# A decoder layer whose attention turns are re-ordered on TensorE, with the outermost key block's relative values summed by Pool

**Profiler page.** One profiled execution on the slowest core, in us unless ns is written; L12 is line 12 of the kernel. 1 busy time (PEld: TensorE's weight loads), 2 busy tenths in 40 slices (PEclk: granted clock), 3 DMA queues, 4 the chain that ended last, 5 costly groups with the idle time before them and its releaser, 6 DMA issues.

```text
span 946.1 us, 22082 instructions
## 1 busy us (share of the span) xinstructions
PE 777.6 (82%) x8502; PEld 547.9 (58%) x8502; DVE 576.2 (61%) x1556; ACT 476.5 (50%) x1296; POOL 137.2 (15%) x239
## 2 busy tenths in 40 slices
PE   4577176898989999789999989999668999999464
PEld 2354043565666666456676666677455777777343
DVE  4334014867858777466767758885385677777222
ACT  2143032766757677456767667774015655655000
POOL 2104000011110112021011110100060012212233
PEclk9889579999999999799999999999799999999687
DMA  9837948047465776897567564521638001000232
GB/s 298 302 134 133 182 145 272 22 117 218 134 200 160 209 218 183 155 200 228 171 205 212 160 195 143 168 59 36 238 89 312 12 36 44 27 31 23 98 97 69
DMA packets 108774, 140.29 MB, mean 148 GB/s; under 512 B 8332, under 2 KB 98093, under 8 KB 107776
## 3 DMA queue, kind: packets, MB, share of 16 engines
q1 hardware_dynamic: 100224, 115.13, 39.0%
q0 software_dynamic: 8448, 23.76, 11.3%
HBM read 81.68 MB, written 59.66 MB: 149 GB/s over the span
## 4 chain that ended last, share of the span: by engine, by line
PE 59%; DVE 9%; issue 5%; DMA 5%; ACT 2%; POOL 1%; POOLq 0%; SPq 0%; DVEq 0%; ACTq 0%
PE ps L1406 11%; PE ps L1448 9%; PE ps L1598 7%; PE ps L1426 7%; PE ps L1564 7%; PE ps L1395 7%; PE ps L1298 3%; DVE far L987 3%; DMA bias<-rel 2%; PE ps L1580 2%; DMA xin<-slots 2%; DVE pT L1004 2%; PE ps L1466 1%; PE ps L1676 1%; ACT rel_out L734 1%
## 5 line engine op out<-in xcount | busy, mean ns | idle before, releaser
L784 ACT ACTIVATE prob<-ps,low 128x384 f32<-128x384 f32 (+7 forms) x256 | 190.9, 751 | 45.9 <-DVE low L991 44.5
L1406 PE MATMUL ps<-idf,prob 128*128 128x128 f32 x1152 | 172.8, 278 | 14.5 <-DVE pT L1004 12.2
L1406 PEld LDWEIGHTS ps<-idf,prob 128*128 128x128 f32 x1152 | 134.0, 143 | 54.3 <-issue 42.7
L797 ACT COPY bandT<-ps 128x384 f32<-128x384 f32 (+2 forms) x192 | 87.3, 455 | 70.9 <-PE ps L1406 68.8
L586 POOL DMA_DIRECT2D q<-qparts x96 | 53.5, 565 | 459.0 <-PE ps L1395 430.0
L987 DVE TENSOR_REDUCE far<-ps 128x1 f32<-128x640 f32 (+4 forms) x160 | 88.9, 556 | 48.6 <-PE ps L1395 32.6
L1395 PE MATMUL ps<-k,q 96*128 96x512 bf16 (+3 forms) x384 | 106.8, 337 | 7.4 <-ACT prob L784 5.9
L991 DVE CUSTOM_DVE_ANT_0 ps<-ps,bias,far 128x384 f32<-128x384 f32 x160 | 100.1, 626 | 5.7
L1448 PE MATMUL ps<-bandT,pvt 128*64 128x64 f32 x2688 | 93.9, 226 | 9.1 <-issue 6.0
L1448 PEld LDWEIGHTS ps<-bandT,pvt 128*64 128x64 f32 x2688 | 85.6, 140 | 20.1 <-issue 19.5
L848 ACT ACTIVATE xp<-ps,xlow 128x77 f32<-128x77 f32 x256 | 78.8, 361 | 31.6 <-DVE xlow L1113 31.6
(11 more groups left out here) (161 smaller groups left out, 1035.4 us busy)
## 6 DMA issues: line engine op xcount, KB each, us to landing
bias<-rel SPq DMA_DIRECT2D x48, 768.0 KB, 6.6
rel<-rel_out SPq DMA_DIRECT2D x56, 512.0 KB, 3.8
q<-qparts POOLq DMA_DIRECT2D x96, 64.0 KB, 4.1
slots<-blank SPq DMA_DIRECT2D x1, 4112.0 KB, 14.4
xin<-slots SPq DMA_DIRECT2D x8, 514.0 KB, 3.5
rel<-border POOLq DMA_DIRECT2D x1, 4096.0 KB, 21.0
bias<-rel SPq DMA_DIRECT2D x8, 512.0 KB, 5.2
pvt<-pvrows POOLq DMA_DIRECT2D x3, 1024.0 KB, 7.4
```

The source lines that it names most:

```text
L784: nc.scalar.activation(probs_of(n, 0, (i + 1) * P), score(n), ACT.Exp, bias=low[:, h % 4:h % 4 + 1], scale=-1.0).then_inc(s_exp, 1)
L797: ins = nc.scalar.copy(to, ps[:, T_BANK + 1, (a - k0) * P:(z - k0) * P].rearrange("p (k n) -> p k n", n=P))
L1406: mm = pe.transpose(ps[:, T_BANK + bank, (kb - k0) * P:(kb - k0 + 1) * P], probs_of(n, kb * P, (kb + 1) * P), idf[:, :])
```

**Old kernel.**

- median of 3 executions: 954.18 us (954.04 to 960.06)
- profiled execution, its own time: 948.1 us
- its span: 946.1 us
- TensorE matmuls busy, share of the span: 777.6 us, 82%
- VectorE: 576.2 us, 61%
- ScalarE: 476.5 us, 50%
- Pool: 137.2 us, 15%
- granted TensorE clock, mean: 0.933 of full speed
- chain of work that ended last: PE 59%, DVE 9%, DMA 5%, issue 5%

**Task.**

```python
b, s, _ = x.shape                                  # 2, 1024
Q, K, V = (proj(Wq), proj(Wk), proj(Wv))
scores = jnp.einsum('bhqd,bhkd->bhqk', Q, K) / SCALE
idx = jnp.clip(r[None, :] - r[:, None], -256, 256) + 256
scores = scores + jnp.einsum('bhqd,qkd->bhqk', Q, pek[idx]) / SCALE
scores = jnp.where(causal[None, None], scores, -jnp.inf)
attn = jax.nn.softmax(scores, axis=-1)
out = jnp.einsum('bhqk,bhkd->bhqd', attn, V)
out = out + jnp.einsum('bhqk,qkd->bhqd', attn, pev[idx])
return out.transpose(0, 2, 1, 3).reshape(b, s, D) @ Wo.T
```

**Patch.** The table of relative values and `rel_values` cover two key blocks instead of three. For turns with three or more key blocks Pool first cuts the outermost block to the keys that are within reach (`affine_select` puts zeros elsewhere) and adds it onto the innermost one, in place, for four heads at a time. The places of the relative terms move; the fold and the turning back stand ahead of a head's transposes, the scores of coming heads behind its values; values of four heads run in two halves at the heads of `VALUES_AT`. In turns with six or more key blocks ScalarE copies both halves of each fourth head, where VectorE copied one.

```diff
@@ -27,6 +27,7 @@
 STACK = len(Q_SLOTS) * HD
 BAND = 3 * P
 ROW = P + BAND
+PV_BLOCKS = 2
...
@@ -298,6 +300,16 @@
                     before = uses[bank_][-1] if uses[bank_] else GROUPS
                     uses[bank_].append(before + (bank_ in [bank for bank, _, _ in banks_of(i_, h_)]))
 
+        def turned_by_act(st, h, bank):
+
+            return bank == 1 or (STEPS[st][1] >= 5 and h % 4 == 3)
+
+        def first_of_quad(st, h, by_act):
+
+            mine = [h_ for h_ in range(h - h % 4, h + 1)
+                    if any(turned_by_act(st, h_, bank) == by_act for bank, _, _ in banks_of(STEPS[st][1], h_))]
+            return mine[0] == h
+
         def transposed(st, h, k0, k1):
 
             i = STEPS[st][1]
@@ -313,8 +325,9 @@
 
 
 
-        PAIR_AT = (4, 5, 7, 8, 10, 11, 13, 14)
-        QUARTER_AT = (3, 6, 9, 12)
+        PAIR_AT = (3, 4, 6, 7, 9, 10, 12, 13)
+        QUARTER_AT = (5, 8, 11, 14)
+        VALUES_AT = (0, 2, 4, 6, 9, 10, 12, 15)
 
...
+        def merges(st, c):
+
+            return sum(i >= 2 for _, i in STEPS[0:st]) * QUADS + c + 1
 
         def rel_from(st):
 
...
@@ -453,11 +470,10 @@
             sp.dma_start(xq_w[:, :, :], xwqT.rearrange("(c p) n -> p c n", p=P)).then_inc(s_xq, 16)
             sp.dma_start(x1[:, GT * 3:GT * 4, 0:D], x_v[3]).then_inc(s_x[3], 16)
             sp.dma_start(xo_w[:, :, :], xwo.rearrange("(c p) n -> p c n", p=P)).then_inc(s_xo, 16)
-            sp.wait_ge(s_set, 2)
-            sp.dma_start(pvrows[0:P, :], border[:, 1, 0:HD]).then_inc(s_pvd, 16)
-            sp.dma_start(pvrows[P + REL:ROW, :], border[:, 1, 0:HD]).then_inc(s_pvd, 16)
             sp.wait_ge(s_pv, 1)
-            sp.dma_start(pvrows[P:P + REL, :].rearrange("(c p) d -> p c d", p=P), pv_in[:, :, :]).then_inc(s_pvd, 16)
+            for n in range(2):
+                sp.dma_start(pvrows[n * REL:(n + 1) * REL, :].rearrange("(c p) d -> p c d", p=P), pv_in[:, :, :]
+                             ).then_inc(s_pvd, 16)
             sp.wait_ge(s_pkp, 4)
             sp.dma_start(pparts.ap().rearrange("t d j -> d t j"), pk_parts[:, :, :]).then_inc(s_pkd, 16)
...
-            pool.wait_ge(s_pvd, 48)
-            for blk in range(3):
+            pool.wait_ge(s_pvd, 32)
+            for blk in range(PV_BLOCKS):
 
                 pool.dma_start(pvt[:, blk, :], bass.AP(tensor=pvrows, offset=blk * P * HD, ap=[[HD, P], [1, P * HD]])
                                ).then_inc(s_pvt, 16)
@@ -616,15 +632,30 @@
             load_k(0, 0, SEQ, 0)
             for k in range(4):
                 pool.wait_ge(s_parts[k], 16 * 4)
+            def merge_ends(st, quads):
+
+                if STEPS[st][1] < 2:
+                    return
+                for c in quads:
+                    pool.wait_ge(s_av, st * QUADS + c + 3)
+                    far_end, near_end = bandT[:, st % 2, 0, 4 * c:4 * c + 4, :], bandT[:, st % 2, 2, 4 * c:4 * c + 4, :]
+                    nc.gpsimd.affine_select(far_end, far_end, pattern=[[0, 4], [-1, P]], compare_op=ALU.is_gt, fill=0.0,
+                                            base=0, channel_multiplier=1).then_inc(s_cut, 1)
+                    pool.wait_ge(s_cut, merges(st, c))
+                    nc.gpsimd.tensor_tensor(near_end, near_end, far_end, ALU.add).then_inc(s_mrg, 1)
+
             for st in range(2, LAST + 1):
+                merge_ends(st - 2, range(QUADS - 1))
                 load_q(st)
+                merge_ends(st - 2, range(QUADS - 1, QUADS))
                 if STEPS[st - 1] == (0, 3):
 
                     load_k(1, SEQ, SEQ + BANK, BANK)
                 if STEPS[st - 2] == (0, 3):
 
                     load_k(2, SEQ + BANK, 2 * SEQ, 0)
-
+            for st in range(LAST - 1, LAST + 1):
+                merge_ends(st, range(QUADS))
 
...
@@ -786,17 +817,18 @@
 
             def copy_t(st, h):
 
+                waited = False
                 for bank, k0, k1 in banks_of(STEPS[st][1], h):
-                    if bank == 1:
-                        act.wait_ge(s_t[1], uses[1][st * HEADS + h])
-
-                        act.wait_ge(s_av, st * QUADS + h // 4 + 1)
-
-                        act.wait_ge(s_rv, 4 * st + 4)
+                    if turned_by_act(st, h, bank):
+                        if not waited and first_of_quad(st, h, True):
+                            act.wait_ge(s_av, st * QUADS + h // 4 + 1)
+                            act.wait_ge(s_rv, 4 * st + 4)
+                            waited = True
+                        act.wait_ge(s_t[bank], uses[bank][st * HEADS + h])
                         for to, a, z in transposed(st, h, k0, k1):
-                            ins = nc.scalar.copy(to, ps[:, T_BANK + 1, (a - k0) * P:(z - k0) * P].rearrange(
+                            ins = nc.scalar.copy(to, ps[:, T_BANK + bank, (a - k0) * P:(z - k0) * P].rearrange(
                                 "p (k n) -> p k n", n=P))
-                        ins.then_inc(s_tc[1], 1)
+                        ins.then_inc(s_tc[bank], 1)
 
             def copy_out(st):
 
@@ -816,9 +848,9 @@
                     for k in range(STAGED):
                         act.wait_ge(s_gu[k], 16 * ((XUNITS - XKV - 1 - k) // STAGED + 1))
                 for h in range(HEADS):
-                    copy_t(st, h)
                     if h in PAIR_AT and st < LAST:
                         rel_copy(st + 1, PAIR_AT.index(h))
+                    copy_t(st, h)
                     for n in issued_at(st * HEADS + h):
                         softmax(n)
                     if h == 2 and st > 0:
@@ -994,12 +1026,11 @@
             def copy_t(st, h):
 
                 for bank, k0, k1 in banks_of(STEPS[st][1], h):
-                    if bank == 0:
+                    if not turned_by_act(st, h, bank):
+                        if first_of_quad(st, h, False):
+                            dve.wait_ge(s_av, st * QUADS + h // 4 + 1)
+                            dve.wait_ge(s_rv, 4 * st + 4)
                         dve.wait_ge(s_t[0], uses[0][st * HEADS + h])
-
-                        dve.wait_ge(s_av, st * QUADS + h // 4 + 1)
-
-                        dve.wait_ge(s_rv, 4 * st + 4)
                         for to, a, z in transposed(st, h, k0, k1):
                             ins = nc.vector.tensor_copy(to, ps[:, T_BANK, (a - k0) * P:(z - k0) * P].rearrange(
                                 "p (k n) -> p k n", n=P))
...
-            def values(st, c, k0, k1):
-
-                if k0 == k1:
-                    return
+            def values(st, c, half_c):
+
                 b, i = STEPS[st]
+                k0, k1 = ((i + 1) * part // 2 for part in (half_c, half_c + 1))
                 for bank in range(2):
                     pe.wait_ge(s_tc[bank], uses[bank][st * HEADS + 4 * c + 3])
                 for kb in range(k0, k1):
@@ -1425,12 +1455,15 @@
                         probs = pT[:, c % 2, k, kb, :] if kb < i - 2 else bandT[:, st % 2, kb + 2 - i, h, :]
                         mm = pe.matmul(ps[32 * k:32 * k + VW, O_BANK, c * P:(c + 1) * P],
                                        values_of(b, kb, h), probs, start=False, stop=False, skip_group_check=True)
-                if k1 == i + 1:
+                if half_c == 1:
                     mm.then_inc(s_av, 1)
 
             def rel_values(st, g):
 
-                first = max(0, 2 - STEPS[st][1])
+                i = STEPS[st][1]
+                first = 0 if i >= 1 else 1
+                if i >= 2 and g == 0:
+                    pe.wait_ge(s_mrg, merges(st, QUADS - 1))
                 if st < LAST:
 
                     pe.wait_ge(s_pick, 4 * st + g + 1)
@@ -1442,13 +1475,13 @@
 
                     pe.wait_ge(s_on, st + 1)
                 for a in range(4):
-                    for blk in range(first, 3):
+                    for blk in range(first, PV_BLOCKS):
                         for e in range(2):
                             q = 8 * (4 * g + a) + 4 * e
                             mm = pe.matmul(ps[64 * e:64 * e + 64, quarter_bank(st, g), a * 64:(a + 1) * 64].rearrange(
                                                "p (h q) -> p h q", q=4),
-                                           pvt[:, blk, (P - 4 - q) * HD:(P - q) * HD], bandT[:, st % 2, blk, :, q:q + 4],
-                                           start=(blk == first), stop=(blk == 2))
+                                           pvt[:, blk, (P - 4 - q) * HD:(P - q) * HD], bandT[:, st % 2, blk + 1, :, q:q + 4],
+                                           start=(blk == first), stop=(blk == PV_BLOCKS - 1))
                 mm.then_inc(s_rv, 1)
 
             def fold_values(st):
@@ -1475,34 +1508,32 @@
                 mm.then_inc(s_of, 1)
 
             pe.wait_ge(s_z, 1)
-            for n in issued_at(-1):
+            for n in issued_at(-1) + issued_at(0):
                 scores(n)
             for st in range(LAST + 1):
-                blocks = STEPS[st][1] + 1
                 for h in range(HEADS):
```

(42 more changed lines are left out.)

**After the run.** The kernel now needs 2.4% more time.

| | before | after |
|---|---|---|
| median | 954.43 us (954.04 to 960.06, 4 executions) | 980.44 us (971.25 to 983.82, 4 executions) |
| ratio over all the runs, 95% interval | | 1.0243 (1.0163 to 1.0324) |
| span of the profiled execution | 946.1 us | 980.3 us |
| first transposes to last fold | 497.2 us | 526.3 us |
| TensorE busy there | 458.9 us | 446.2 us |

The account below looks back on a forecast made before the run. TensorE was taken to bound the attention turns, busy 434.91 of 470 us. The sum was 954 - 26 (relative values) - 8 (batches) - 3 (copies) + 29 (waits for q) = 946 us, range 925 to 968.

Parts of the forecast that it names:

- 29 us come back: At the relative scores in the attention turns: TensorE waits some 3 us for q in ten turns, adding 29 us.
- The work removed: Relative values on TensorE: a third of 1.62 us per quarter goes, over 4 quarters and 12 turns, 26 us.
- the second failed step: TensorE's attention turns: fewer batches of values take off 8 us, copies handed from VectorE to ScalarE 3 us.
- Fewer batches of values: On TensorE: at most 0.19 us for each of some 60 batches that go, 8 us allowing for overlap.
- copies handed to ScalarE: VectorE hands copies to ScalarE in the attention turns: 3 us come off.
- Pool's own work: Pool's cut and sum: 512 columns add in about 1.2 us, with the cut perhaps 2.2 us.
- The strongest way to the slow side: Cut slower than the add, q late under bias traffic: waits of 5 us in eleven turns, 55 us, giving 972 us.

**Why the prediction was wrong.**

I forecast 946 us in a range of 925 to 968; it took 980.4 us.

**The main cause was seen and priced at too little.** The change put Pool's cut and sum for the third four heads ahead of the loads of q. That they would have to wait for values ending with the turn's last head, that TensorE would want q three heads later, and that it would wait some 3 us in ten turns, 29 us, was forecast, and came as ten waits of 31.1 us together. But the price of a late q is not its waits. With the loads of q moved one place forward in Pool's queue, and nothing else, the changed kernel took 937.3 us instead of 980.4: 43 us. In the attention turns TensorE's idle time fell by 25.4 us and its busy time by 16.7 us (both without 16 matmuls that one of the traces doesn't have). Behind nine of the ten waits the clock was granted at 1.2 instead of 2.4 GHz: eight times for 3.4 us, which cost about 1 us of busy time each, and once, behind the longest wait of 5.1 us, for 24 us, which cost 7.1 us. The failed step is "29 us come back": the term counted the time in which TensorE stood still and left out that in which it then ran at half speed. It should have been 43. The late q is the main cause of the measured outcome; with the wait for the same values put ahead of the loads of q in the kernel before, and nothing else changed, that kernel took 985.7 us, 29 more than without.

The Trainium skill ("TensorE: Matmul & The Clock Gate", Part 1: The HAM clock gate) says that the array runs at 1.2 GHz after being idle and at 2.4 GHz once it has been busy for a while. The trace agrees at the wait of 3.13 us, with a granted clock of 1.00 before and during it and of 0.50 behind it. How long the clock stayed low behind the longest wait, 24 us in which TensorE was mostly busy, that sentence doesn't account for. By that rule each wait should have been priced at its length and a stretch of slow work.

**The work removed was sized rightly.** A third of the relative values in twelve turns was to save 26 us. With the two blocks and Pool's sum alone TensorE's busy time fell by 25.0 us and the kernel by 22 us (934.6 against 956.8 us). New were 9.7 us of waits for Pool's last sum, which in that order comes just too late. In the changed kernel, whose relative values start two heads later, that wait showed once, 1.0 us.

**The new order, the second failed step, was priced on its gain alone.** Fewer batches of values and copies handed to ScalarE were to bring 8 and 3 us. With the new order alone the kernel took 959.9 against 956.8 us, a ratio of 1.003. In its trace the saving was there in small, 5.0 us of TensorE's busy time, but 11.5 us of idle time came against it: most visibly, before the relative scores, 7 us more for VectorE to empty the shared bank and 4 us more for ScalarE's copy, and 4.5 us before the turning back, which stands one head behind the fold. The handing over of copies was not timed without the order; the transposes' waits for VectorE's copies fell by 4 us, and the time didn't fall.

**Added up by measurements:** 954 - 22 for the two blocks + 3 for the order + 43 for the late q is 978 us, against 980.4 measured. Of the error of 34 us, 14 lie in the price of the late q, 14 in the new order, and 4 in the removed work; 2 are left over. The two big misses are of one size, and either alone would have given 960 us, inside the range. The late q is the cause of the slowdown, but it took both to be so far from the forecast.

**Pool's own work was sized well and harmless.** Cut and sum were put at 2.2 us for four heads; they took 0.64 and 1.27 us. With the loads of q put forward they are all still there, and the kernel is 2% faster than before.

**The strongest way to the slow side was near the time but not its reason.** I named 972 us for longer waits, 5 us in eleven turns. The waits were as short as in the forecast, 3.1 us in the mean; the rest came from the slow work and the order. Nor was the cut slower than the add: it took half of its time.

**What to carry to other kernels.**

A queue that issues loads early is an engine with a duty. Before work goes onto it, ask for each load behind that work what the new work waits for, when the load's data is wanted, and put the load ahead; here one line moved was 43 us.

Where an engine with a gated clock is the bound, price a stall of a few us at its length plus the slow stretch behind it: here some 17 us of slower work came with 25 us of idle time. The trace of the kernel before can have such a stall to read the price from; here it had two, of 4.5 and 4.3 us, with a granted clock of 0.50 behind them. And when a change has an algebraic part and a reordering, time each alone: here all of the gain was in the first.

**What the runs showed of the hardware.**

- Waits of TensorE of only 1.8 to 3.6 us, at the head of turns in which it was otherwise nearly always busy, were followed by some 3 us at half clock in eight of nine cases; the one of 2.6 us that ends at 280.18 us was not. What sets the exception these runs don't show. At the tenth, of 5.1 us, the clock stayed at half for some 24 us, though from 217 us on TensorE was busy about 5 of each 6 us; why was not tried. In the kernel before with q late, a wait of 5.6 us was followed by 6.8 us at half clock.
- The same loads of 64 KB took different times to land in different kernels: in the attention turns a median of 4.5 us before, 3.9 us in the changed kernel, 5.2 us in it with q loaded early, and 6.1 us in the kernel before with q loaded late. Other traffic is the likely reason; it was not varied.
- Pool's cut of 128x512 fp32 took 0.64 us, half of the 1.27 us of its sum of two such tiles.
